# Seven token tiles of 128 instead of eight of 112 in a four-layer gated decoder

**Profiler page.** One profiled execution on the slowest core, in us unless ns is written; L12 is line 12 of the kernel. 1 busy time (PEld: TensorE's weight loads), 2 busy tenths in 40 slices (PEclk: granted clock), 3 DMA queues, 4 the chain that ended last, 5 costly groups with the idle time before them and its releaser, 6 DMA issues. The chain is left out here.

```text
span 2528.4 us, 33898 instructions
## 1 busy us (share of the span) xinstructions
PE 2335.0 (92%) x9778; PEld 1382.9 (55%) x9779; DVE 1021.3 (40%) x2555; ACT 715.9 (28%) x1671; POOL 382.9 (15%) x528
## 2 busy tenths in 40 slices
PE   7899999988888899998999999599999999699898
PEld 4444444444655566666455554255655555346586
DVE  5645455444334333345522224771222223602375
ACT  2445353530110566665011110301111110151221
POOL 6000000001122100000011115301111112500151
PEclk9999999998999999999999999699999999899899
DMA  9401010022773000002256645143444442551220
GB/s 328 130 1 34 0 34 0 0 83 93 244 245 122 29 18 10 10 14 91 90 188 199 195 142 158 42 140 107 146 157 135 152 155 90 162 185 37 87 88 29
DMA packets 170882, 263.63 MB, mean 104 GB/s; under 512 B 13326, under 2 KB 106894, under 8 KB 170285
## 3 DMA queue, kind: packets, MB, share of 16 engines
q1 hardware_dynamic: 139821, 185.96, 23.0%
q0 software_dynamic: 16000, 49.30, 6.6%
q10 hardware_dynamic: 14976, 27.27, 2.9%
HBM read 212.68 MB, written 49.81 MB: 104 GB/s over the span
## 5 line engine op out<-in xcount | busy, mean ns | idle before, releaser
L1157 PE MATMUL bank<-f2r_wd,f2b_hT 128*128 (+1 forms) x300 | 137.2, 593 | 1.4 <-DVE f2b_hT L1261 1.4
L1138 PE MATMUL bank<-f2r_wg,f2b_xT 128*128 x400 | 129.2, 467 | 2.0 <-issue 2.0
L1138 PE MATMUL bank<-f2r_wu,f2b_xT 128*128 x400 | 127.1, 461 | 0.0
L1595 PE MATMUL bank<-l0a_vo,l0a_zT 128*112 128x512 f32 x256 | 115.5, 594 | 2.9 <-DVE l0a_zT L1756 2.9
L1248 DVE TENSOR_TENSOR f2b_h<-bank,f2b_acted 128x352 f32<-128x352 f32 x50 | 26.2, 525 | 203.3 <-PE bank L1138 203.3
L1659 ACT ACTIVATE l0a_p<-l0a_p,l0a_low 112x375 f32<-112x375 f32 x128 | 77.2, 607 | 91.0 <-DVE l0a_low L1749 89.9
L1138 PEld LDWEIGHTS bank<-f2r_wu,f2b_xT 128*128 128x128 f32 x400 | 76.5, 191 | 42.9 <-issue 1.0
L1739 DVE CUSTOM_DVE_ANT_0 l0a_p<-bank,xn 112x375 f32<-112x375 f32 x128 | 70.3, 549 | 70.6 <-PE bank L1567 39.9
L1565 PE MATMUL bank<-l_kvcT,xnT 128*112 128x375 f32 x256 | 92.3, 482 | 5.0 <-ACT xnT L1688 5.0
L2488 POOL TENSOR_SCALAR f_below<-l_raw,l_half 128x512 f32<-128x512 f32 x33 | 58.4, 1783 | 233.5 <-POOLq L286 197.0
L1926 PEld LDWEIGHTS bank<-l1w_v,ctxT 128*125 128x125 f32 x768 | 88.7, 188 | 8.5 <-issue 0.6
(11 more groups left out here) (408 smaller groups left out, 4439.8 us busy)
## 6 DMA issues: line engine op xcount, KB each, us to landing
slot_rows<-zeros SPq DMA_DIRECT2D x2, 7424.0 KB, 41.8
slot_rows<-f2b_y ACTq DMA_DIRECT2D x50, 256.0 KB, 3.8
f1r_wg<-in_l_wg SPq DMA_DIRECT2D x16, 704.0 KB, 4.4
f1r_wu<-in_l_wu SPq DMA_DIRECT2D x16, 704.0 KB, 5.9
f2r_wg<-in_l_wg SPq DMA_DIRECT2D x16, 704.0 KB, 4.5
f2r_wu<-in_l_wu SPq DMA_DIRECT2D x16, 704.0 KB, 5.9
xn<-in_l_w_ffn SPq DMA_DIRECT2D x11, 768.0 KB, 4.4
l_raw<-in_l_w_ffn SPq DMA_DIRECT2D x11, 768.0 KB, 4.4
```

The lines of the kernel that those rows point to most:

```text
L1138: mm = pe.matmul(bank[:, 0:width], xT[:, v, k, :], w[:, bass.ds(at, 1), k, :].rearrange("p o f -> p (o f)"), start=(k == 0), stop=(k == KD ...
L1157: mm = pe.matmul(bank_y[v][:, :], hT[0:fn, v, c, :], wd[0:fn, bass.ds(at, 1), c, :].rearrange("p o f -> p (o f)"), start=(c == 0), stop=(c ...
L1595: mm = pe.matmul(s.bank[7][0:TOK, :], zT[:, b % 2, j, :], vo[:, j, :], start=(j == 0), stop=(j == GH - 1))
```

**Starting point.**

| what | value |
|---|---|
| median of three runs | 2526.84 us |
| profiled execution, its own time | 2530.18 us |
| its span in the trace | 2528.4 us |
| TensorE busy | 2335.0 us (92%) |
| VectorE busy | 1021.3 us (40%) |
| ScalarE busy | 715.9 us (28%) |
| GpSimd busy | 382.9 us (15%) |
| TensorE busy, 350 to 400 us (first attention) | 50.00 of 50 us, clock 1.00 |
| TensorE busy, 1000 to 1050 us (second attention) | 48.48 of 50 us, clock 1.00 |
| TensorE busy, 1600 to 1650 us (recurrence) | 28.32 of 50 us, clock 0.59 |
| TensorE busy, 2150 to 2200 us (last combine stage) | 34.08 of 50 us, clock 0.87 |

**Task.**

```python
x = x + tanh(g_xattn[0]) * latent_attention(layernorm(x), ctx, ids)      # 16 heads, low-rank, masked by ids
x = x + tanh(g_ffn[0]) * moe(layernorm(x))        # 16 experts, top 2, 2 shared, width 256, biases
x = x + tanh(g_xattn[1]) * attention(layernorm(x), ctx)                  # 16 heads of 32
x = x + tanh(g_ffn[1]) * moe(layernorm(x))        # top 4, width 352, at most 256 tokens an expert
x = x + tanh(g_xattn[2]) * recurrence(layernorm(x), ctx)                 # one state row for each batch, then a layer norm
x = x + tanh(g_ffn[2]) * moe(layernorm(x))        # top 6, width 352
x = x + tanh(g_xattn[3]) * attention(layernorm(x), ctx and x itself)     # one head of 512
x = x + tanh(g_ffn[3]) * ternary_ffn(layernorm(x))                       # weights rounded to -1, 0, 1 times a scale
```

**Patch.** The 896 tokens of x are laid out as seven tiles of 128 tokens that take no notice of the batches. All that is done for each token (layer norms, routing, shared experts, gathers, the ternary part, the adds to x) goes by these tiles. Attention still goes by batches of 112; the mix of batch b is copied in one or two parts to the tiles that hold its tokens, and the output product and the add of a tile come one step later, when the next batch is there too. In the last attention the shares are divided by their sums ahead of the transposes, where before the add multiplied by the inverse. The combine stages gather through eight buffers instead of four, begin with two gathered rows ahead of the first piece of the shared expert, and take four more for each piece instead of five. The recurrence's weights are loaded after the last expert rows are stored.

```diff
+P = 128
+TILES = NT // P
+HALF_TILES = TILES // 2
+MOST_TILES = TILES - HALF_TILES
...
+def tile_parts(b):
+    of = []
+    if b:
+        of.append((b - 1, slice(0, (P - TOK) * b), slice(P - (P - TOK) * b, P)))
+    if b < TILES:
+        of.append((b, slice((P - TOK) * b, TOK), slice(0, TOK - (P - TOK) * b)))
+    return of
...
-        self.x = sb("x", [TOK, B, D])
+        self.x = sb("x", [P, TILES, D])
...
 router_stage
-            for b in range(B):
-                out = s.bank[b % 4][0:TOK, :]
+            for b in range(TILES):
+                out = s.bank[b % 4][0:P, :]
...
-                    mm = pe.matmul(out, hT[0:fn, c, b * TOK:(b + 1) * TOK], wd[0:fn, c, :],
+                    mm = pe.matmul(out, hT[0:fn, c, b * P:(b + 1) * P], wd[0:fn, c, :],
...
 combine_stage
-    DEPTH = 4
+    DEPTH = 8
...
             if state:
+                sp.wait_ge(outputs_stored, 1)
                 state.load(sp)
...
-            for j in range(top_k * B):
-                k, b = j // B, j % B
+            for j in range(top_k * TILES):
+                k, b = j // TILES, j % TILES
                 if j >= DEPTH:
                     pool.wait_ge(combined, j - DEPTH + 1)
...
+            combine_some(2)
             for q in range(PIECES):
...
-                combine_some(5 * (q + 1))
+                combine_some(2 + 4 * (q + 1))
...
 latent_attention_stage
-                for j in range(GH):
-                    mm = pe.matmul(s.bank[7][0:TOK, :], zT[:, b % 2, j, :], vo[:, j, :],
+                for j in range(GH):
+                    mm = pe.matmul(s.bank[7][:, :], zT[:, i % 2, j, :], vo[:, j, :],
...
-                    if 0 <= n - 2:
-                        project(g, n - 2)
+                    if 0 <= n - 3:
+                        project(g, n - 3)
...
-                dve.tensor_copy(zT[:, b % 2, :, :], s.bank[6][:, 0:GH * TOK].rearrange("p (h n) -> p h n", h=GH))\
-                   .then_inc(z_copied, 1)
+                mixed = s.bank[6][:, 0:GH * TOK].rearrange("p (h n) -> p h n", h=GH)
+                for i, of, to in tile_parts(b):
+                    op = dve.tensor_copy(zT[:, i % 2, :, to], mixed[:, :, of])
+                op.then_inc(z_copied, 1)
...
 cache_attention_stage
+                if n < B:
+                    dve.wait_ge(e_done, n + 1)
+                    dve.reciprocal(inv[:, m], total[:, m]).then_inc(inv_done, 1)
+                    dve.wait_ge(inv_done, n + 1)
+                    dve.tensor_scalar(p[:, n % 2, :], p[:, n % 2, :], inv[:, m], None, ALU.mult).then_inc(p_done, 1)
...
 ternary_ffn_stage
-                for b in range(B):
+                for b in range(TILES):
...
-                            mm = pe.matmul(s.bank[4 + b % 4][0:TOK, :],
-                                           hT[:, u % 2, part, c % UNIT, b * TOK:(b + 1) * TOK],
+                            mm = pe.matmul(s.bank[4 + (u * TILES + b) % 4][0:P, :],
+                                           hT[:, u % 2, part, c % UNIT, b * P:(b + 1) * P],
```

More of the change, by code:

```diff
@@ L107, in __init__ @@
         self.bank = [self.banks[:, i, :] for i in range(8)]
[L108 to L114, removed]
+        self.key_ids = sb("key_ids", [P, T])
+        self.ids_i = sb("ids_i", [P, TILES], I32)
+        self.stats = sb("stats", [P, TILES, 6])
+        self.mv = sb("mv", [P, TILES, 2])
+        self.sd = sb("sd", [P, TILES])
+        self.rstd = sb("rstd", [P, TILES])
         self.context_life = ExitStack()
@@ L120, in recurrence_vectors @@
             ctx.enter_context(self.nc.sbuf_tensor(n, [rows, D], F32))
-            for n, rows in (("state_rows", B), ("gamma", TOK), ("beta", TOK)))
+            for n, rows in (("state_rows", B), ("gamma", P), ("beta", P)))
     def sems(self, stage, *names):
@@ L143, in _ @@
         def _(sp):
-            sp.dma_start(s.x[:, :, :], d["x"].rearrange("b p d -> p b d")).then_inc(loaded, 16)
+            sp.dma_start(s.x[:, :, :], d["x"].rearrange("b t d -> (b t) d").rearrange("(n p) d -> p n d", p=P)).then_inc(loaded, 16)
             sp.dma_start(s.raw_g[:, 0:4], d["g_xattn"].partition_broadcast(128)).then_inc(loaded, 16)
@@ L220, in _ @@
         def _(dve):
-            for n in range(B + 4):
-                if n < B:
+            for n in range(TILES + 4):
+                if n < TILES:
                     dve.bn_stats(s.stats[:, n, :], s.x[:, n, :]).then_inc(stats_done, 1)
-                if 1 <= n < B + 1:
+                if 1 <= n < TILES + 1:
                     b = n - 1
@@ L239, in _ @@
         def _(act):
-            for n in range(B + 3):
-                if n < B:
+            for n in range(TILES + 3):
+                if n < TILES:
                     act.wait_ge(mv_done, n + 1)
-                    act.activation(s.sd[:, n:n + 1], s.mv[:, n, 1:2], ACT.Sqrt, bias=s.eps[0:TOK, :]).then_inc(sd_done, 1)
+                    act.activation(s.sd[:, n:n + 1], s.mv[:, n, 1:2], ACT.Sqrt, bias=s.eps[0:P, :]).then_inc(sd_done, 1)
                 if n >= 3:
@@ L252, in _ @@
         def _(pe):
-            for n in range(B):
+            for n in range(TILES):
                 pe.wait_ge(norm_done, n + 1)
@@ L332, in logit_parts @@
                 pe.wait_ge(gate_loaded, 16)
-                pe.wait_ge(copied, (half + 1) * (B // 2))
+                pe.wait_ge(copied, TILES if half else HALF_TILES + 1)
                 for k in range(KD):
@@ L340, in logits @@
                 pe.wait_ge(parts_copied, half + 1)
-                for b in range(half * (B // 2), (half + 1) * (B // 2)):
-                    t = b % (B // 2)
-                    pe.matmul(logits_of(s)[:, b, :], parts[:, half, t * TOK:(t + 1) * TOK], s.sum_parts[:, :],
+                for b in range(HALF_TILES, TILES) if half else range(HALF_TILES):
+                    pe.matmul(logits_of(s)[:, b, :], parts[:, b * P:(b + 1) * P], s.sum_parts[:, :],
                               start=True, stop=True)
-            for b in range(B):
+            for b in range(TILES):
                 turn(b)
-                if gate_loaded and b == B - 2:
+                if gate_loaded and b == TILES - 2:
                     logit_parts(0)
@@ L384, in router_stage @@
         hT = sb("hT", [128, FC, NT])
[L385 to L391, removed]
+        slot_all = sb("slot_all", [P, top_k, TILES])
+        slot_i = sb("slot_i", [P, top_k, TILES], U32)
+        in_block = sb("in_block", [P, top_k, TILES])
+        start_of = sb("start_of", [P, top_k, TILES])
+        at_place = sb("at_place", [P, 2, MOST_TILES, BLK], F32R)
+        in_blocks = sb("in_blocks", [P, MOST_TILES, NB])
+        token_in = sb("token_in", [P, 2, MOST_TILES, NB], F32R)
         if biases:
@@ L419, in router_stage @@
[L419 to L422, removed]
+            gates = sb("gates", [P, E + 2, TILES])
+            gT = sb("gT", [E + 2, TILES * P])
+        lmax = sb("lmax", [P, TILES])
+        shifted = sb("shifted", [P, TILES, E])
+        expd = sb("expd", [P, TILES, E])
+        denom = sb("denom", [P, TILES, E])
+        esum = sb("esum", [P, TILES])
+        einv = sb("einv", [P, TILES])
@@ new lines, in router_stage @@
+        scores = sb("scores", [P, TILES, E])
+        top = s.weights
+        top_i = sb("top_i", [P, TILES, 8], U32)
+        top_f = sb("top_f", [P, TILES, 8])
+        wsum = sb("wsum", [P, TILES])
+        winv = sb("winv", [P, TILES])
+        hot = sb("hot", [P, top_k, TILES, E])
+        part = sb("part", [P, TILES, E])
+        mix = sb("mix", [P, TILES, E]) if biases else None
+        chosen = sb("chosen", [P, TILES, E])
+        running = sb("running", [P, TILES + 1, E])
+        kept = sb("kept", [P, TILES, E])
@@ L423, in router_stage @@
+        place = sb("place", [P, TILES, E])
+        kept_k = sb("kept_k", [P, TILES])
+        counts = sb("counts", [P, E])
+        over_t = sb("over_t", [P, E, 7])
+        blocks = sb("blocks", [P, E])
+        upto = sb("upto", [P, E])
+        first = sb("first", [P, E])
+        first_slot = sb("first_slot", [P, E])
         at = sb("at", [1, NB, E])
@@ L429, in router_stage @@
         logits = logits_of(s)
-        ranks = s.bank[5][0:TOK, 0:B * E]
-        rank = ranks.rearrange("p (b e) -> p b e", b=B)
-        counted = s.bank[5][0:TOK, B * E:B * E + E]
+        ranks = s.bank[5][0:P, 0:TILES * E]
+        rank = ranks.rearrange("p (b e) -> p b e", b=TILES)
+        counted = s.bank[5][0:P, TILES * E:TILES * E + E]
         block = ctx.enter_context(nc.Block())
@@ L489, in _ @@
                 pe.wait_ge(gates_ready, 1)
-                for b in range(B):
-                    mm = pe.transpose(s.bank[6 + b // 4][0:E + 2, (b % 4) * TOK:(b % 4 + 1) * TOK], gates[:, :, b],
-                                      s.ident[0:TOK, 0:TOK])
+                for b in range(TILES):
+                    mm = pe.transpose(s.bank[6 + b // 4][0:E + 2, (b % 4) * P:(b % 4 + 1) * P], gates[:, :, b],
+                                      s.ident[0:P, 0:P])
```

(104 more changed lines are left out.)

296 lines of the change are left out of this document (134 added, 162 removed).

**Outcome.** The kernel now needs 1.5% less time.

The changed kernel takes 2490.75 us (median of four runs, 2487.78 to 2491.34) against 2527.17 us before: a ratio of 0.9846, 95% interval 0.9832 to 0.9861, which is 36 us. That is the side that was forecast, but 58 us were forecast and the time lies 2.75 us above the range.

A forecast was written before the change was run, and what follows sets the result against it. TensorE, busy in 92% of the span, was taken to bound almost the whole kernel. Products 43.7 us, last combine stage 11, norms and recurrence about 5, less 2 for late weights, made about 58: 2469 us, between 2450 and 2488.

The forecast's parts named there:

- TensorE's eighth: Products with a token tile as weights: 512 columns move for 112 or 128 tokens, so seven tiles remove an eighth.
- the last combine stage: Layer 2's combine stage: held by the gathers, not TensorE; fewer gathers and eight buffers were to gain 11 us.
- The removed products: Attention outputs, shared expert's down products and ternary output: 43.7 us saved, all of it on the path.
- the second attention: Second attention's output product: an eighth fewer, 4.1 us saved, all on the path.
- the scaling in the third: Third attention's scaling of shares: hidden on half idle ScalarE and VectorE, with time left by the later output product.
- the late load in layer 1's combine stage: Recurrence's weights, loaded only after the last expert rows are stored: a cost of 2 us.
- the weights that the third attention waits for: Third attention, products behind its norm: the prediction gave no term for a longer wait for weights.
- The product's own term: Third attention's output product: an eighth fewer, 3.6 us saved.
- the sum of six gathers fewer at 1.45 us and 8.2 us of waits for a buffer: Last combine stage: six fewer gathers give 8.7 us, and eight buffers remove GpSimd's 8.2 us of waits.
- TensorE as next in line: Last combine stage: TensorE would bound next, so with 2.7 us of down product already counted, 11 us was taken.
- the 5 forecast for it and the seven norms: Seven layer norms and the recurrence: each loses one tile of a VectorE-fed pipeline, 0.55 us and more, about 5 us.
- The rival that was named: First two attentions: 56 exposed second copies cost 39 us, a lower clock perhaps 21, giving about 2529 us; slower 0.02.

**Why the prediction had the side right and the size wrong.**

**What the change gained is TensorE's eighth.** The kernel went from 2527.17 to 2490.75 us. With the removed products alone put back, one of seven output products computed twice in each group and all else at seven tiles, it took 2526.17 us, 0.9999 of the time before (interval 0.9986 to 1.0011). The mechanism forecast is right: a product whose stationary operand is a token tile costs the same for 112 and 128 tokens, so seven of them cost seven eighths. In the first attention one of its instructions starts 0.43 us behind the other, at the median, with either width. That the time came back so closely is in part a balance: with the products put back, the last combine stage and the recurrence were still 10.5 and 3.1 us shorter than before, and layer 1's combine stage was 4.8, the third attention 5.5 and the second 2.7 us longer.

The Trainium skill, in "TensorE: Matmul & The Clock Gate" (Step-by-step: what each phase is for), says that loading the stationary operand takes time by its columns. The trace agrees in the direction, with a median of 177 ns for 112 columns and 190 for 128, and these loads lie beside products of 0.59 us.

**The removed products came near their price; what failed is what else was counted or left out.** The prediction took 43.7 us for them, "all of it on the path". Put back, they cost 35.4 us by the medians (2526.17 - 2490.75) and some 39 by the two ratios. By stage they cost 13.6 us where 14.4 were forecast in the first attention, 3.7 for 4.1 in the second, 3.4 for 3.6 in the third, 7.0 for 5.4 in the ternary part, 8.2 for 8.1 in the router stages, but 5.2 for 8.1 in the combine stages: in the last of these the product was not on the path at all and cost nothing. The forecast of 58 us in all was missed by 22 us by the medians, and by 19 in the two traces, whose spans differ by 38.9. Five steps of it make up 16 of these 19: the second attention (3.1), the scaling in the third (4.5), the last combine stage (4.3), the late load in layer 1's combine stage (2.0) and the weights that the third attention waits for (2.0).

- The second attention gained 1.0 us of the 4.1 forecast. The prediction took the whole product as time on the path; what it hid was left out. Each group of eight batches now has one step without an output product, and that step takes 9.18 us where the others take 9.59: 0.41 us saved and not 0.87. In the timeline after, TensorE goes from the transposes straight to the next keys and meets ScalarE, which has not yet copied the last transposes out of the bank that the keys need:

```profile
935.79 0.89 PE L1980 MATMUL bank<-ident,l1a_p 112*125 112x112 f32 x6 [0.30 <-ACT l1a_pT L2068]
936.88 2.47 PE L1940 MATMUL bank<-ctxT,l1w_k 128*128 128x375 f32 x7 [0.20 <-ACT l1a_pT L2068]
```

  The product had been hiding that copy. The product doubled in another step cost its full price there, 3.7 us in all.

- The third attention, from its first scores, became 0.9 us longer instead of 3.6 shorter. The product's own term held; what failed is that the scaling of the shares was put at nothing, on a half idle VectorE with time to spare. It stands behind an add that waits for the output product, and in the last round no scores fill the gap. VectorE's add and scaling there, and TensorE's transposes that wait for it:

```profile
2330.05 0.75 DVE L2454 SCALAR_TENSOR_TENSOR x<-bank,tanh_g,x 128x512 f32<-128x512 f32 x1 [6.59 <-PE bank L2369]
...
2331.83 0.47 DVE L2464 TENSOR_SCALAR l3a_p<-l3a_p,l3a_inv 112x487 f32<-112x487 f32 x1
2332.36 0.68 PE L2345 MATMUL bank<-ident,l3a_p 112*125 112x112 f32 x4 [2.35 <-DVE l3a_p L2464]
```

  TensorE waits 2.35 us, and in this trace its granted clock then falls. The changed kernel, from 2326 to 2342 us in steps of four (busy us of PE, PEld, DVE, ACT, POOL, then the clock and DMA):

```profile
2326.00:2330.00 4.00, 4.00 (x14) 1.75 (x12) 0.00 (x0) 0.00 (x0) 0.00 (x0) 1.00 0.18 54
2330.00:2334.00 4.00, 1.65 (x12) 1.64 (x12) 2.15 (x5) 1.21 (x4) 0.00 (x0) 0.90 0.33 128
2334.00:2338.00 4.00, 4.00 (x27) 4.00 (x26) 0.00 (x0) 0.00 (x0) 0.00 (x0) 0.67 0.03 10
2338.00:2342.00 4.00, 4.00 (x16) 2.09 (x15) 0.28 (x1) 0.22 (x1) 0.00 (x0) 1.00 0.01 4
```

  A clock of 0.67 is a mean between half and full speed, 1.2 and 2.4 GHz. With the scaling put ahead of the add, the stretch was 4.2 us shorter: the hole and the slow mixes behind it. In another run whose program is the changed kernel's in this stage, the hole was the same, the clock stayed at 1.00 and the stretch was 2.6 us longer than with the scaling ahead. So the fall of the clock comes on top in some runs only.

**The last combine stage gained 9.4 us; 11 and the 2.7 of its product were forecast.** The step that failed is the sum of six gathers fewer at 1.45 us and 8.2 us of waits for a buffer. A pace of 1.45 us already holds a share of those waits, some 0.17 us a gather, and the sum takes it that a gather needs 1.25 us, 0.95 and a gap of 0.30, once no buffer is waited for. With eight buffers the waits fell to 0.9 us, but GpSimd's issue of a gather grew, so that six gathers fewer took only 1.7 us off its busy time. The group before, then after (x count | busy us, mean ns | idle before):

```profile
L929 POOL DMA_INDIRECT f2c_rows<-slot_rows,slots x48 | 49.6, 1033 | 53.5 <-ACT f2c_spare L965 32.6 <-issue 12.7 <-DVE x L989 8.2
```

```profile
L946 POOL DMA_INDIRECT f2c_rows<-slot_rows,slots x42 | 47.9, 1140 | 45.1 <-ACT f2c_spare L982 32.6 <-issue 11.6 <-DVE x L1006 0.9
```

In this trace over half of the excess is in two gathers of 3.2 and 3.3 us, and one of them lies on a burst of adds, in GpSimd's and VectorE's timelines after:

```profile
2119.43 0.95 POOL L946 DMA_INDIRECT f2c_rows<-slot_rows,slots  x1 [0.30 <-issue]
2120.68 3.19 POOL L946 DMA_INDIRECT f2c_rows<-slot_rows,slots  x1 [0.30 <-issue]
2124.17 0.94 POOL L946 DMA_INDIRECT f2c_rows<-slot_rows,slots  x1 [0.30 <-DVE x L1006]
```

```profile
2120.98 2.06 DVE L1006 SCALAR_TENSOR_TENSOR x<-f2c_rows,weights,x 128x512 f32<-128x512 f32 x3
2123.26 0.75 DVE L1006 SCALAR_TENSOR_TENSOR x<-f2c_rows,weights,x 128x512 f32<-128x512 f32 x1 [0.21 <-DMA f2c_rows<-slot_rows,slots]
```

The 3.19 us gather spans the three adds that follow one another and ends before the single one is through. But the 3 us gathers are not needed for the loss: with the products put back, and with the scaling ahead of the add, this stage has the same gathers and adds, no gather took over 1.5 us, and the mean was still 1.11 us. Nor does every add stretch a gather: in the changed kernel's trace 26 of the 42 took under 1 us, some of them with an add beside them most of the time. With the adds of that stage left out, and nothing but a column of zeros written in their place, all 42 gathers took 942 to 948 ns and the stage 63.0 us: the pace that the sum had assumed. The prediction had cut its sum to 11 us with TensorE as next in line; but without the adds, and with all of TensorE's work, the stage was 18.4 us shorter than before. So TensorE was not what came next there, and it is luck that the cut brought the forecast nearer.

The Trainium skill, "SBUF — State Buffer" (Who interferes with whom), says that a VectorE instruction with two SBUF inputs contends with a GpSimd instruction that reads SBUF. The add of gathered rows to x has two such inputs; the trace agrees as far as the adds decide, and no run here shows which access of the gather is held up.

Eight buffers alone, in the first and last combine stages of the kernel before, gave 0.9991 of its time, with an interval that holds 1; in its trace the last combine stage was 4.9 us shorter, the mean gather took 1.05 us and none over 1.68 us. Gathers beside adds were thus stretched before the change too, where those without an add beside them took 0.92 to 0.94 us. What raised the mean from 1.05 to 1.11 or more in the changed kernel, the order of the adds or the larger tiles, was not tried.

**The recurrence gained 3.1 us of the 5 forecast for it and the seven norms.** Its stage went from 34.4 to 31.3 us. The norm and router stages of layers 1 and 2 gained 2.9 and 4.1 us together with their products; with the products put back they were still 0.5 and 1.1 us shorter than before, about what the norms gave there. That of layer 0 differs too much from run to run. Ahead of the third attention the norm's transposes end 0.6 us sooner, but the products behind them then wait for their weights, 8.1 us for 5.8 before, and that part is 2.0 us longer. Why the weights land later there was not tried.

**The late load of the recurrence's weights cost more than the 2 us forecast.** TensorE's wait for them in layer 1's combine stage, before and after, and what follows:

```profile
1536.75 5.72 PE L859 MATMUL bank<-ctx_sums,l2a_w_in 128*128 128x8 f32 x32 [2.06 <-DMA beta<-in_l_beta]
```

```profile
1522.23 6.99 PE L875 MATMUL bank<-ctx_sums,l2a_w_in 128*128 128x8 f32 x32 [4.99 <-DMA beta<-in_l_beta]
```

The wait is 2.9 us longer and the 32 small products behind it 1.3 us, so this stage is 1.3 us longer although its down product lost an eighth. The load was not tried at its old place by itself: with eight buffers in this stage its tiles lie, by the order of the allocations, where the last expert rows are still being stored from.

The rival that was named, exposed second copies of the mixes in the first two attentions, did not happen: the first gained nearly all that its product is worth, and TensorE's wait for a copied mix there is 3.2 us for 2.9. It was also counted too high: the copies rose from 32 to 56 in each of the two, so the second copies are 48 and not 56, and with the split the median copy in the first attention takes 420 ns where it took 625.

**What to carry to other kernels.**

In this kernel a stationary tile of 112 columns cost as much TensorE time as one of 128 (594 and 596 ns an instruction), so tokens are worth packing across batches where the work goes by tokens; the gain is TensorE's time, and only where TensorE ends the wait. Before a product is taken out of a loop, look what it was hiding: a copy, a bank or a load that follows it becomes the new wait. An instruction put on an idle engine is late if it stands behind one that waits; place it by what it must precede, and check the last round, where less work fills the gap.

**What the runs showed of the hardware that was not expected.**

A gather's issue of 128 rows on GpSimd took 0.94 to 0.95 us with no VectorE add beside it. Beside adds with two SBUF inputs it took up to 3.28 us in one trace of the changed kernel's combine stage and up to 1.47 and 1.49 us in two others; the mean was 1.11 to 1.14 us in all three, where it was 1.03 before. A hole of 2.35 us in TensorE cost 1.9 us more behind it in two traces: in 4 us close behind it the granted clock was 0.67 and 0.59, and in the first of them mixes of 0.83 us took up to 1.49. In a third trace with the same hole the clock stayed at 1.00 and 0.3 us was lost behind it.
